# Reciprocal square roots as chains of small VectorE operations, and DMA issues on ScalarE's queue, in an eight-core RWKV-style layer

**Trace summary.** How to read it: one execution, slowest core, us unless ns; L and a number is a source line. 1 busy time by engine, 2 the same in 40 slices (tenths; PEclk the granted TensorE clock), 3 DMA queues, 4 the chain that set the end, 5 groups by cost and what they waited for, 6 DMA issues and landing times. The chain is left out here.

```text
span 238.2 us, 4546 instructions; the slowest of 8 cores (235.3 to 238.2 us)
## 1 busy us (share of the span) xinstructions
PE 190.1 (80%) x1276; PEld 165.1 (69%) x1276; DVE 146.0 (61%) x616; ACT 117.4 (49%) x317; POOL 128.3 (54%) x245
## 2 busy tenths in 40 slices
PE   1358888899839939755268579999999999999993
PEld 1258786799739809631166255999989899989993
DVE  5382346433386995789867886648999944425122
ACT  2277968653515403100002033369758975996551
POOL 6001678899995986899799689480222200000000
PEclk9999799999976995999758956999999999999999
DMA  5599201746421454360505340750500000000000
GB/s 146 154 365 303 78 1 46 202 115 176 104 70 45 128 141 131 90 176 24 154 1 140 98 117 1 202 155 0 159 20 12 0 3 11 4 0 1 14 0 11
DMA packets 21448, 21.44 MB, mean 90 GB/s; under 512 B 2726, under 2 KB 20784, under 8 KB 21168
## 3 DMA queue, kind: packets, MB, share of 16 engines
q1 hardware_dynamic: 20992, 20.77, 31.1%
q10 hardware_dynamic: 432, 0.39, 0.6%
HBM read 6.21 MB, written 0.26 MB: 27 GB/s over the span
## 5 line engine op out<-in xcount | busy, mean ns | idle before, releaser
L805 ACT ACTIVATE late<-bank,vec 128x128 f32<-128x128 f32 x144 | 40.6, 371 | 14.8 <-PE bank L503 14.7
L503 PE MATMUL bank<-late,w 128*128 128x128 f32 x288 | 39.0, 284 | 0.1
L503 PE MATMUL bank<-w,late 128*128 128x128 f32 x288 | 38.0, 279 | 1.0 <-ACT late L805 1.0
L503 PE MATMUL bank<-mul,ones_hd 128*128 128x128 f32 (+2 forms) x72 | 28.6, 489 | 12.8 <-POOL mul L871 8.6
L503 PEld LDWEIGHTS bank<-late,w 128*128 128x128 f32 x288 | 35.5, 196 | 3.0 <-issue 2.2
L503 PEld LDWEIGHTS bank<-w,late 128*128 128x128 f32 x288 | 34.4, 192 | 2.4 <-ACT late L805 1.8
L503 PE MATMUL bank<-m_terms,ident 128*128 128x128 f32 x144 | 23.7, 334 | 11.0 <-issue 9.6
L1137 DVE TENSOR_TENSOR terms<-bank,moves 128x64 f32<-128x64 f32 x128 | 28.2, 220 | 5.6 <-DMA moves<-send 2.9
L1144 DVE TENSOR_REDUCE bank<-terms 128x8 f32<-128x72 f32 x128 | 29.6, 231 | 2.6
L503 PEld LDWEIGHTS bank<-m_terms,ident 128*128 128x128 f32 x144 | 22.2, 244 | 12.7 <-issue 12.6
L503 PEld LDWEIGHTS bank<-mul,ones_hd 128*128 128x128 f32 x72 | 12.2, 208 | 19.9 <-POOL mul L871 12.4
(11 more groups left out here) (170 smaller groups left out, 333.6 us busy)
## 6 DMA issues: line engine op xcount, KB each, us to landing
ops<-send SPq DMA_DIRECT2D x64, 128.0 KB, 2.5
w<-in_w SPq DMA_DIRECT2D x2, 2304.0 KB, 12.2
moves<-send SPq DMA_DIRECT2D x32, 128.0 KB, 2.5
moves<-send SPq DMA_DIRECT2D x32, 64.0 KB, 2.1
x_tok<-in_x SPq DMA_DIRECT2D x2, 256.0 KB, 5.2
late<-in_w SPq DMA_DIRECT2D x2, 256.0 KB, 6.8
late<-in_wmod ACTq DMA_DIRECT2D x1, 256.0 KB, 6.8
out<-x_tok SPq DMA_DIRECT2D x4, 64.0 KB, 1.5
```

Of the source, the lines that this page charges most:

```text
L503: return pe.matmul(out, lhs_t, rhs, start=start, stop=stop)
L805: act.activation(hid[n_ % 2][:, m, :], ps_ffn[n_ % 3][:, m * N:(m + 1) * N], ACT.Silu, bias=vec[:, BE1 + part * HB + m:BE1 + part * HB + m ...
```

**Timings so far.**

| what | value |
| --- | --- |
| median of 3 runs | 239.16 us (238.84 to 240.19) |
| span of the profiled execution, slowest core | 238.2 us |
| busy in the span: PE / DVE / ACT / POOL | 190.1 / 146.0 / 117.4 / 128.3 us |
| PE, DVE, ACT, POOL busy in 80 to 100 us | 14.87, 15.99, 4.61, 16.52 of 20 us |
| PE, DVE, ACT, POOL busy in 100 to 120 us | 8.89, 17.28, 0.68, 18.47 of 20 us |
| PE, DVE, ACT, POOL busy in 160 to 180 us | 19.86, 17.66, 15.12, 3.44 of 20 us |
| PE, DVE, ACT, POOL busy in 200 to 220 us | 19.71, 7.83, 17.03, 0.00 of 20 us |
| move and add of the state walk (L1137, L1144), 128 of each | 28.2 and 29.6 us, 220 and 231 ns each |
| first step of the experts (rt_h, L785) of tile 4 starts | 141.1 us |

**Reference program.**

```python
a = _l2norm(heads(proj(x_a, W_a)))
b = _l2norm(heads(proj(x_b, W_b)))
def step(S, ins):
    r_t, w_t, k_t, v_t, a_t, b_t = ins
    Sa = jnp.einsum('bhvk,bhk->bhv', S, a_t)
    S = S * jnp.exp(w_t)[:, :, None, :] + Sa[..., None] * b_t[:, :, None, :] + v_t[..., None] * k_t[:, :, None, :]
    o = jnp.einsum('bhvk,bhk->bhv', S, r_t)
    return (S, o)
...
normed = ((gm - mu) * jax.lax.rsqrt(var + GN_EPS)).reshape(Bs * Ts, D)
x = x + ga * (normed * gn_w + gn_b, gated, times W_o)
...
h = _layernorm(x, axis=-1) * (1 + cb) + sb
x = x + gb * ffn(h)      # shared expert plus the 8 experts, hidden width 512, weights w1 and w2
```

**Change tried.**

- The roots are taken on VectorE alone. `root` is nine small operations for the input's layer norm (128x4, twice), the norms of a and b (128x16, eight times) and the group norm (128x16, four times); `root_of_column` is seven operations on one column for the second layer norm, four times. Part of their operands lie in PSUM, in the bank of the state's ring. The steps of a root stand in VectorE's order between steps of other work. ScalarE's Sqrt steps and VectorE's reciprocals ahead of them are gone.
- The moves of the transition matrices of tiles 0 to 4 are issued by ScalarE's queue; tiles 5 to 7 stay with SyncE.
- The order of q, k and b in `send` is changed, so that GpSimd's two multiplications of the decayed terms of one level are one operation of twice the size.
- The sums of the key-query tree of own tiles stay in bank 5, and those of the p tree go to bank 6 instead of bank 2.
- The table of planned times is new for every step, and with it the order of each engine's steps. VectorE's first statistics of the input stand behind the first three steps on the gates.

```diff
@@ -21,21 +21,25 @@
 
 RANKS = [1, 2, 2]
 LN_EPS, GN_EPS, NORM_EPS, GATE_MIN = 1e-5, 6.4e-4, 1e-6, 0.25
-PROJ = ["b", "a", "w", "k", "v", "r", "g"]
-
-
-B0 = 0
-K0 = B0 + N
-Q0 = K0 + N
-P0 = Q0 + N
+PROJ = ["a", "b", "w", "k", "v", "r", "g"]
+
+
+Q0 = 0
+K0 = Q0 + N
+B0 = K0 + N
+P0 = B0 + N
 M0 = P0 + N
 WIDTH = M0 + N
 SENDS = 4
 
+
 RING = 32
 
 O_PARTS = 2
+
+SENT_BY_ACT = 5
+ROOT_STEPS, COLUMN_STEPS, TUNED = 9, 7, 0.703952253
 O_BUFS = 3
 
...
-    "act_gn": [112.38, 139.37, 159.4, 178.67],
-    "act_ln1": [8.71, 15.2],
-    "act_ln2": [120.58, 144.22, 164.25, 183.52],
-    "act_norm": [15.29, 20.04, 24.67, 30.35, 43.22, 48.68, 62.33, 79.69],
-    "dve_gates": [11.68, 12.08, 12.52, 13.03, 13.23],
-    "dve_keep": [7.11],
-    "dve_lnrec": [7.4, 12.41],
-    "dve_stat": [5.91, 6.11, 6.51, 6.71, 10.48, 10.68, 11.08, 11.28],
-    "sp_send": [29.31, 34.27, 41.76, 66.62, 73.14, 94.93, 116.18, 127.76],
-    "sp_send_m": [46.72, 51.68, 61.64, 78.58, 85.19, 106.92, 132.76, 144.69],
+    "act_send_m": [50.85, 59.05, 74.67, 82.59, 101],
+    "dve_gates": [10.98, 11.38, 11.84, 17.33, 17.55],
+    "dve_keep": [12.17],
+    "dve_root": [23.53, 23.73, 23.94, 24.15, 24.35, 24.56, 24.76, 24.97, 25.18, 27.87, 28.33, 28.53, 28.74, 28.95, 29.15, 29.36, 29.57, 29.77, 32.46,
+    "dve_stat": [12.25, 12.49, 12.87, 13.11, 13.77, 14.08, 15.93, 18.54],
+    "sp_send": [37.86, 44.95, 50.8, 58.96, 74.55, 90.09, 118.04, 138.23],
+    "sp_send_m": [106.78, 125.3, 143.29],
-         "dve_lnvar": 2, "dve_lnrec": 2, "act_ln1": 2, "dve_mod": 2, "dve_modp": 2, "dve_gates": 5, "dve_scores1": 2, "dve_rank1": 2, "dve_rank2": 2,
+FIRST = {"act_send_m": 0}
...
@@ -360,9 +368,11 @@
         bank = [ctx.enter_context(nc.psum_tensor(f"bank{i}", [128, 512], F32)) for i in range(8)]
         ps_sums = bank[1]
         ps_m, ps_u = ps_sums[:, 0:N], ps_sums[:, N:2 * N]
-        ps_p = bank[2]
+        ps_p = bank[6]
         ps_late = bank[4]
         ps_mod, ps_gates, ps_mod_late = bank[5][:, 0:2], bank[6], bank[6][:, 256:258]
+        root_x = {done: bank[7][:, RING * K + 64 * i:RING * K + 64 * (i + 1)].rearrange("p (x n) -> p x n", x=4)
+                  for i, done in enumerate(("ln1_root", "norm_root", "gn_root"))}
         ring = bank[7][:, 0:RING * K].rearrange("p (c k) -> p c k", k=K)
         ps_ffn = [bank[0], bank[3], bank[2]]
         ps_mid, ps_turn, ps_gn = bank[4][:, 0:128], bank[4][:, 128:256], bank[4][:, 256:384]
...
@@ -386,7 +396,7 @@
         ps_ln1 = ps_late[:, 3 * N:4 * N]
 
         def ps_kq(t):
-            return bank[5 + t % 2]
+            return bank[5 if is_own(t) else 5 + t % 2]
 
         S = {}
 
...
@@ -419,6 +429,15 @@
             if value > 0:
                 eng.wait_ge(ev(name), value)
 
+        def send_transitions(eng, t):
+            wait(eng, "p_new2", own(t) + 1)
+            wait(eng, "moved", (t - 1) * C)
+            wait(eng, "s_terms", (own(t) - 1) * O_PARTS)
+            some = slice(0 if is_own(t) else N, 2 * N)
+            for row in range(K):
+                eng.dma_start(moves[t % 2][row:128:K, :, some], send[t % SENDS][:, P0 + some.start:P0 + some.stop])\
+                    .then_inc(ev(f"m_sent{t % 2}"), 16)
+
         def bc(ap, shape):
             return ap.to_broadcast(shape)
 
...
@@ -449,8 +468,17 @@
         def pairs(ap, l):
             return ap.rearrange("p (g i j) -> p g i j", i=2 ** l, j=2 ** l)
 
+        def right_left(t, l):
+
+            h = 2 ** l
+            both = send[t % SENDS][:, Q0 + h:Q0 + h + 2 * (K0 - Q0 - h)].rearrange("p (x y i) -> p x y i", x=2, i=h)
+            return both[:, :, ::2, :]
+
+        def decays(t, l):
+            return dec[:, span(t)] if l == 0 else lam[l - 1][:, :]
+
         def decay(t, l):
-            at = dec[:, span(t)] if l == 0 else lam[l - 1][:, :]
+            at = decays(t, l)
             b_ = at.rearrange("p (g two o) -> p two g o", two=2, o=1)
             return b_[:, 0], b_[:, 1]
 
...
@@ -481,17 +509,10 @@
                     wait(sp, "m_mul", t - 1)
                     wait(sp, "u_mul", t - 1)
                     for row in range(K):
-                        sp.dma_start(ops[t % 2][row:128:K, :, :], send[t % SENDS][:, K0:K0 + 2 * N]).then_inc(ev(f"sent{t % 2}"), 16)
+                        sp.dma_start(ops[t % 2][row:128:K, :, :], send[t % SENDS][:, Q0:Q0 + 2 * N]).then_inc(ev(f"sent{t % 2}"), 16)
                 if step == "sp_send_m":
-
                     sp.wait_ge(ev("m_ready"), t + 1)
-                    wait(sp, "p_new2", own(t) + 1)
-                    wait(sp, "moved", (t - 1) * C)
-                    wait(sp, "s_terms", (own(t) - 1) * O_PARTS)
-                    some = slice(0 if is_own(t) else N, 2 * N)
-                    for row in range(K):
-                        sp.dma_start(moves[t % 2][row:128:K, :, some], send[t % SENDS][:, P0 + some.start:P0 + some.stop])\
-                            .then_inc(ev(f"m_sent{t % 2}"), 16)
+                    send_transitions(sp, t)
                 if step == "sp_store":
                     sp.wait_ge(ev("out_ready"), own(t) + 1)
                     sp.dma_start(out_d[own(t) * N:(own(t) + 1) * N, :], acc[:, own(t), :]).then_inc(ev("stored"), 16)
...
@@ -691,10 +711,6 @@
                     raw_gates = ps_gates[:, 0:256].rearrange("p (g d) -> p g d", g=2)
                     act.activation(gates[:, :, :], raw_gates, ACT.Copy).then_inc(ev("gates_copied"), 1)
                     act.activation(gate_abs[:, :, :], raw_gates, ACT.Abs).then_inc(ev("gates_copied"), 1)
-                if step == "act_ln1":
-                    act.wait_ge(ev("ln1_inv"), part + 1)
-                    some = slice(part * PRE, (part + 1) * PRE)
-                    act.activation(ln1_rstd[:, some], ln1_var[:, some], ACT.Sqrt).then_inc(ev("ln1_rstd"), 1)
                 if step == "act_h1":
                     half, at = t // PRE, t % PRE * N
                     if t == 0:
...
@@ -743,12 +759,9 @@
                     act.wait_ge(ev("g_tanh"), own(t) + 1)
                     act.activation(gate[:, span(own(t))], gate_tanh[t % 2][:, :], ACT.Identity, bias=one_half[:, :], scale=0.5)\
                         .then_inc(ev("g_ready"), 1)
-                if step == "act_norm":
-                    act.wait_ge(ev("inv_done"), t + 1)
-                    wait(act, "norm_turned", t - 1)
-                    by_head = ab_rn[t % 2][:, :].rearrange("p (h o) -> p h o", o=1)
-                    act.activation(ab_wide[t % 2][:, :].rearrange("p (h k) -> p h k", k=K), bc(by_head, [128, HEADS, K]), ACT.Sqrt)\
-                        .then_inc(ev("rn_wide"), 1)
+                if step == "act_send_m":
+                    act.wait_ge(ev("m_ready"), t + 1)
+                    send_transitions(act, t)
                 if step == "act_m":
                     act.wait_ge(ev("m_summed"), t + 1)
                     if t >= SENDS:
...
@@ -917,11 +921,9 @@
                             pool.wait_ge(ev(f"lam_done{l - 1}"), t + 1)
                             pool.wait_ge(ev(f"kq_new{l - 1}"), t + 1)
                         wait(pool, f"kq_new{l}", t)
-                        _, (k_l, _), (_, q_r), _ = tree_left_right(t, l)
-                        lam_l, lam_r = decay(t, l)
-                        for x, (at, by) in enumerate(((k_l, lam_r), (q_r, lam_l))):
-                            to = terms_kq[l][:, x, :, 2 ** l].rearrange("p (g i) -> p g i", i=2 ** l)
-                            pool.tensor_tensor(to, at, bc(by, [128, N >> (l + 1), 2 ** l]), ALU.mult).then_inc(ev(f"dec_kq{l}"), 1)
+                        by = decays(t, l).rearrange("p (g x o) -> p x g o", x=2, o=1)
+                        to = terms_kq[l][:, :, :, 2 ** l].rearrange("p x (g i) -> p x g i", i=2 ** l)
+                        pool.tensor_tensor(to, right_left(t, l), bc(by, [128, 2, N >> (l + 1), 2 ** l]), ALU.mult).then_inc(ev(f"dec_kq{l}"), 1)
                     if step == f"pool_dp{l}":
                         if l == 0:
                             pool.wait_ge(ev("p_ready"), own(t) + 1)
...
@@ -968,6 +970,52 @@
 
         @block.vector
         def _(dve):
+            def root(part, to, n_, done, round_):
+
+
+                x, b, c, w = [root_x[done][:, i, 0:n_] for i in range(4)]
+                y0, y1, s = [root_y[done][:, i, 0:n_] for i in range(3)]
+                count = round_ * (ROOT_STEPS + 1) + part + 1
+                dve.wait_ge(ev(done), count)
+                if part == 0:
+                    dve.tensor_scalar(y0.bitcast(I32), x.bitcast(I32), -0.5, float(0x5F1FFFF9), ALU.mult, ALU.add).then_inc(ev(done), 1)
+                if part == 1:
+                    dve.tensor_tensor(b, x, y0, ALU.mult).then_inc(ev(done), 1)
+                if part == 2:
+                    dve.scalar_tensor_tensor(out=c, in0=b, scalar=-TUNED, in1=y0, op0=ALU.mult, op1=ALU.mult).then_inc(ev(done), 1)
+                if part == 3:
```

(120 more changed lines are left out.)

260 lines of the change are left out of this document (118 added, 142 removed), and 105 rows, old and new, of the table PLAN.

**Estimate beforehand.** TensorE was taken to bound the kernel from about 140 us, GpSimd and VectorE sharing the limit ahead. Tile 4's experts 4 us earlier and 2 us in the expert stage gave 239 - 6 = 233 us, range 226 to 240.

**After the run.** Run time went up by 1.6%.

The changed kernel took 243.86 us (median of 4 runs, 242.73 to 244.45), the kernel before beside it 239.68 us (238.84 to 241.27, 4 runs). The ratio is 1.0164, with a 95% interval from 1.0098 to 1.0231: slower by 1.6%. The ratios in this document leave out executions in which one die of the chip ran slower than the other at a lower granted clock, and can differ by up to 0.5% from the ratio of the two medians. The profiled execution had a span of 242.7 us.

A forecast was written before the change was run, and what follows sets the result against it.

The forecast's parts named there:

- the front loses 2 us: First operations of the kernel: 2 us lost, as statistics wait behind the gates and nine dependent steps replace reciprocal and Sqrt.
- The root chains were taken as cheap: Roots on VectorE: 154 small operations added, at up to 0.17 us each.
- The walk was to pay 3 us: VectorE's state walk ahead of tile 4's output: about 27 root steps fall among it, costing 3 us.
- The strongest way to a slower kernel: Root chains stretch VectorE's walk, delay all own tiles; with the later front 243 us; chance of slower 0.13.
- ScalarE's queue was to start the walk 5 us earlier: Tile 0's transitions, issued from ScalarE's queue instead of behind SyncE's tree issues, let the walk start about 5 us earlier.
- The joined decays were to give 4 us: GpSimd ahead of tile 4's output: 48 decayed terms become 24 larger ones, 0.2 us saved each, 4 us.
- The table loads were to give 2 us in the expert stage: ScalarE: nearly all 29 table loads, 37 us, go; those between 200 and 215 us give 2 us for denser experts.
- the 4 us that the sum had for tile 4's experts: Earlier start: later of walk (5 less 3) and GpSimd (4 less front's 2), plus some from shorter waits on ScalarE.
- The forecast's rule that the end moves with the first experts step of tile 4: From about 140 us: end comes earlier only as tile 4's experts (141.1 us) start earlier or TensorE's last 97 us get denser.

**Why the forecast of a faster kernel was wrong.**

The forecast was 233.0 us, 226 to 240, with 0.78 for faster. The kernel took 243.86 us where the one before took 239.68 (ratio 1.0164, 1.0098 to 1.0231). Direction and range were both missed.

**The main cause of the slower result is the new order of VectorE's first operations.** The first statistics of the input now stand behind three steps on the gates. Those wait for the modulation and gate matmuls, so VectorE sat idle for 7.06 us until 11.52 us with its input there, and the statistics, the nine root steps and the normalization (12.78 to 16.79 us) all came behind that. The first mixed input h started at 17.81 us instead of 14.87, and the first normalized b at 29.70 instead of 23.80. With the statistics and their root alone moved ahead of the gates, and all else of the change kept, the ratio fell from 1.0164 to 0.9965 (0.9923 to 1.0007), and each milestone down to the experts of tile 4 came 3.3 to 3.7 us earlier. By the ratios that is 2.0%, by the medians 3.4 us of the 4.2 us lost: the whole loss, or most of it. In VectorE's timeline of the kernel after the cause is one bracket, the idle time ahead of the copy of the modulation:

```profile
11.52 0.28 DVE L1058 COPY mod<-bank 128x2 f32<-128x2 f32 x2 [7.06 <-PE bank L524]
```

*The step that failed: "the front loses 2 us".* The right fact had been read from the diff, the statistics behind the gates, and was given the wrong size and the wrong place in the sum. Going by the milestones, the front lost 2.9 us at the first h and 5.9 at the first b; early statistics gave 3.5 us back at each. The sum set those 2 us against 4 us saved on GpSimd, as if either of the two could hide the other. But the front is in series with all that follows: every tile's work comes after the first h, so a delay there moves the later steps by its length, as the run with the early statistics showed at each of them.

The other 3.0 us at the first b aren't the statistics: from the first h to the first b it is 8.9 us before and 11.9 after, with early statistics too. TensorE's timelines place them. b waits for the matmul on the widened root (`ab_wide`), and eight pairs of projection matmuls of the next tile stand ahead of it. The first of these pairs and that matmul, in the kernel after and then in the one before:

```profile
25.45 0.80 PE L524 MATMUL bank<-h,w_prev 128*128 128x128 f32 x2 [0.55 <-ACT h L719]
...
29.03 0.64 PE L524 MATMUL bank<-ident,ab_wide 128*128 128x128 f32 x2
```

```profile
21.48 0.49 PE L503 MATMUL bank<-h,w_prev 128*128 128x128 f32 x2
...
23.37 0.39 PE L503 MATMUL bank<-ident,ab_wide 128*128 128x128 f32 x2
```

The eight pairs take 3.6 us where they took 1.9, and begin 1.0 us later counted from the first h (7.6 against 6.6 us). The root itself is done at 26.75 us, 2.3 us ahead of its matmul, so in this tile the chain isn't what b waits for.

**Why there was no gain even without that.** Five other steps of the sum, each with what was measured in its place:

*The root chains were taken as cheap, because their operations are small.* Nine dependent steps start 0.21 us apart, where the reciprocal and Sqrt they replace were two operations. With the old order of all engines kept, the kernel with the chains had the ratio 1.0211 (1.0153 to 1.0269) and the one without 0.9929 (0.9893 to 0.9966): the chains cost 2.8%, some 6.8 us. From the floor of a and b's norms to their root spread to 128 columns the time rose from 1.0 to 2.0 us before to 2.4 to 3.1, even against a Sqrt whose table load is in the shorter figure. TensorE's matmuls wait for the results: 3.8 us in eight waits for the roots of the norms, 2.2 us in two for those of the group norms, and 2.3 us instead of 0.5 for the input of the experts. Without the chains the first two are 0.3 us together. The forecast counted the time of the operations on VectorE and not the latency of a chain on the way to a matmul. The steps of the chains stood there where the old places were, not tuned for them: 2.8% is their price in that order. In the new order it isn't known; TensorE has two waits for the roots of the norms there, 3.6 us in all. Putting the old roots into the new order made it 9% slower than the kernel after (1.1054). The h of the first three tiles then start 8 us apart, as the roots' steps stand in places that were made for the chains, and this says nothing of the chains' own price.

*The walk was to pay 3 us for the roots among its steps (27 steps, which at the 0.17 us of the forecast would be 4.6). Where they stand alone in its gaps they cost some 0.5 us.* In VectorE's timeline of the kernel after, root steps fill the gaps between a move and its add:

```profile
68.60 0.22 DVE L1184 TENSOR_TENSOR terms<-bank,moves 128x64 f32<-128x64 f32 x1
68.74 0.17 DVE L983 TENSOR_TENSOR bank<-bank,norm_root_y 128x16 f32<-128x16 f32 x1
68.86 0.24 DVE L1191 TENSOR_REDUCE bank<-terms 128x8 f32<-128x72 f32 x1
69.00 0.17 DVE L985 SCALAR_TENSOR_TENSOR bank<-bank,norm_root_y 128x16 f32<-128x16 f32 x1
69.13 0.22 DVE L1184 TENSOR_TENSOR terms<-bank,moves 128x64 f32<-128x64 f32 x1
```

The moves stand 0.53 us apart with a root step in both gaps, and as far without. In the first four tiles nine pairs of moves have two steps of a root's work between them and nothing else; seven stand 0.53 us apart, and the two with a root's last, widened step 0.62 and 0.98. The room is limited: with the chains in the old order three or four such steps between two moves made it 0.69 to 0.88 us.

The strongest way to a slower kernel had the chains stretch the walk and delay all own tiles, which with the later front gave 243 us. That is near the measured 243.86, and partly by luck. The later front and the delay of the own tiles came true: from the start of the walk to the walk of tile 4 it is 55.3 us where it was 48.8. But the chains in the walk's gaps aren't the reason. In the old order the same stretch takes 51.4 us with the chains and 50.2 without, so about 1.3 us go with them there, and the greater part came with the new order.

*ScalarE's queue was to start the walk 5 us earlier.* It started at 64.57 us instead of 64.69, with a front that was 3 us late. The issue did start 2.8 us earlier than before, though the transitions were ready 3.0 us later. But the walk began 9.3 us after the first issue, not 6.6. The eight issues took 5.2 us of the queue, about as before (5.1; the 6.9 us that the forecast took for them is a third of a row that holds the issues of three tiles). What grew is the time to landing: eight issues of 64 KB now shared the DMA engines with those of SyncE, of 128 KB each, which ran until 60.7 us. For the first nine of these issues it was 3.7 us in the median and up to 4.7, where it had been 2.0 to 2.1. The Trainium skill, "DMA: Bandwidth & Descriptors", section "Issuing engines are not separate DMA queues", says that transfers started by different engines interleave on the same 16 DMA engines, and that only sequencer time is saved. By that rule, this trace agrees: the 5.9 us between ready and issue went, 2.7 of them came back in the transfer, and the DMA engines were busy for 0.83 of the time from 55 to 60.5 us, where it was 0.46 from 58 to 65 us before. With the statistics early, the queue was worth 1.0% (0.9965 against 1.0061 with all moves on SyncE). The mechanism was right, and its size was 2.5 us at the walk's start, counted from the first b, and 2.3 us at the end, instead of 5. (The kernels with the moves on SyncE also have two of its issues for `ops` later in the order, to make room.)

*The joined decays were to give 4 us ahead of tile 4's output.* One joined operation took 0.456 us where two took 0.64, as forecast; over the whole kernel GpSimd was busy 3.6 us less (128.3 and 124.7). With the joined decays and their layout alone, in the old order, the kernel took 238.26 us, ratio 0.9929 (0.9893 to 0.9966). But tile 4's experts then started at 141.05 us, where they had started at 141.12. So the gain was 0.7%, and it lies behind that point: GpSimd's saved time didn't bring tile 4 forward in that order. Which wait gave it back in the expert stage was not followed further.

*The table loads were to give 2 us in the expert stage, and some more ahead of it by shorter waits on ScalarE.* Of the 4 us that the sum had for tile 4's experts this second part is 2, and no row stood behind it. ScalarE's busy time fell from 117.4 to 75.9 us, and neither gain was seen where the order stayed and the chains took the loads' place. In the old order the stage behind the first experts step took 97.1 us without the loads and 93.6 with them. The experts of tile 4 started at 146.49 us without the loads and at 141.05 with them. The chains stand in the place of the loads there, and cost more than the loads had; what the loads alone cost wasn't measured.

**What held of the forecast.** The stage did get shorter, by more than the 2 us allowed: 94.9 us before, 88.9 after. Busy times of the two stages (columns: window, length; PE, PEld, DVE, ACT, POOL busy and counts; granted clock; DMA share and GB/s), of the kernel before and then of the kernel after:

```profile
141.00:236.00 95.00, 92.36 (x715) 83.67 (x714) 56.36 (x239) 65.67 (x196) 21.20 (x16) 0.97 0.14 37
```

```profile
151.00:241.00 90.00, 85.33 (x695) 79.05 (x694) 57.70 (x259) 47.93 (x177) 16.65 (x11) 1.00 0.13 37
```

But the missing table loads aren't the reason, since in the old order the stage got longer without them (97.1 against 93.6 us). The records show two others. One is a late start: twenty fewer matmuls are recorded in the stage, since more of the later tiles' work is done ahead of it, and TensorE is busy 7.0 us less. The other is the granted clock, 1.00 where it was 0.97. How much each gives was not isolated. With early statistics and, beside them, the products for tile 6's transition matrices moved behind the start of tile 4's experts, start and length are seen to go together: tile 4's experts started 2.3 us earlier, tile 5's 5.1 us later, TensorE's busy time between 145 and 175 us fell from 29.51 to 25.84 us, the stage took 96.7 us, and the kernel 245.71 us against 240.48. The forecast's rule that the end moves with the first experts step of tile 4 holds only while the tiles behind it arrive in time.

**What stays open.** In the new order with early statistics tile 4's experts still start 7.1 us later than before. The walk starts 3.4 us earlier, then 6.2 us are lost up to the walk of tile 4 (55.0 against 48.8 us) and 4.4 from there to the experts (32.0 against 27.7). In the old order the chains add 1.3 and 2.4 us to these two stretches (50.2 to 51.4 and 27.4 to 29.8). So the larger part of both seems to come with the order in which the tiles take turns, but in the new order the two were not separated: the price of the chains was measured in the old order alone.

**What to carry to other kernels.**

Look first at the head of a pipeline: whatever the new order puts ahead of the first operation that everything needs costs nearly its full length at the end (here 3.5 us at the first step and 3.2 to 3.7 at every later one). Price a small-operation chain by its latency to the engine that waits for it, steps times their distance, and not by its busy time; between steps of another dependent chain the same operations can be free, as long as they fit into its gaps (here one step in each, not two). To price one part of a change that came with a new order, put it alone into the old order: undone inside the new one it can measure mostly the misfit (here the old roots made the kernel 22.5 us slower in the new order and 6.8 us faster in the old).
